# First attention of a two-layer vision tower: Q, K and V from one pass of split operands, rotation of q and k on VectorE

## What was changed

The weights Wq, Wk, Wv lie side by side, and weights, rows and biases are split into a high part (float32r) and a low part, so that a product is three single-pass products. All results of the projection come out as rows; biases enter as products with a row of ones. VectorE turns both k and q; q is then transposed by TensorE. ScalarE normalises by scale and bias, and writes the second normalised rows where GpSimd copied them before. GpSimd keeps the statistics alone. Logits use split operands too. The hardware loop becomes straight code, and most doubled buffers are single. The core of the diff:

```diff
@@ preparation (in the block of the tokenizer)
-                nc.gpsimd.tensor_copy(wqs0[:, :, 0::2], wq0[:, :, 1::2]).then_inc(c["swapped"], 1)
-                nc.gpsimd.tensor_copy(wqs0[:, :, 1::2], wq0[:, :, 0::2]).then_inc(c["swapped"], 1)
+                pool.wait_ge(c["high"], 3)
+                low_part(nc.gpsimd, wqkv[:, :, :], wqkvh[:, :, :], wqkvl[:, :, :]).then_inc(c["low"], 1)
...
+                high(nc.scalar, wqkv[:, :, :], wqkvh[:, :, :]).then_inc(c["high"], 1)
...
@@ TensorE
-                def project_q(b, slot):
-                    pe.wait_ge(s["xt_ready"], b + 1)
-                    for w, o in ((wq0, bank[1]), (wqs0, bank[2])):
-                        for m in range(KD):
-                            for k in range(KD):
-                                ins = nc.tensor.matmul(o[:, ROWS * m:ROWS * m + ROWS], w[:, k, P * m:P * m + P], xt0[slot][:, k, :],
-                                                       start=(k == 0), stop=(k == KD - 1))
-                    ins.then_inc(s["q_ps"], 1)
+                def project(b):
+                    pe.wait_ge(s["xl"], b + 1)
+                    for t in range(TPB):
+                        rows = slice(P * t, P * t + P)
+                        qk, v = kvbank[:, t, :], bank[1][:, D * t:D * t + D]
+                        nc.tensor.matmul(qk, ones0[:, :], brow[:, 0:2 * D], start=True, stop=False)
+                        nc.tensor.matmul(v, ones0[:, :], brow[:, 2 * D:3 * D], start=True, stop=False)
+                        for k in range(KD):
+                            x = (x0h[:, k, rows], x0l[:, k, rows])
+                            product(qk, x, (wqkvh[:, k, 0:2 * D], wqkvl[:, k, 0:2 * D]), False, k == KD - 1)
+                            ins = product(v, x, (wqkvh[:, k, 2 * D:3 * D], wqkvl[:, k, 2 * D:3 * D]), False, k == KD - 1)
+                    ins.then_inc(s["qkv_ps"], 1)
...
+                for b in range(B):
+                    values_by_keys(b)
+                    if b + 1 < B:
+                        turn_x(b + 1)
+                    turn_q(b)
+                    through_wo(b)
+                    if b + 1 < B:
+                        project(b + 1)
+                    if b >= 1:
+                        turn_x1(b - 1)
+                    attend(b)
+                    if b >= 1:
+                        logits_of(b - 1)
@@ VectorE
+                def x_low(b):
+                    dve.wait_ge(s["xh"], b + 1)
+                    low_part(nc.vector, by_chunk(bank[0]), x0h[:, :, :], x0l[:, :, :]).then_inc(s["xl"], 1)
+
+                def products(to1, to2, done, at):
+                    src = kvbank[:, :, at:at + D]
+                    nc.vector.tensor_tensor(to1[:, :, :], src, rope[:, 0, :, :], ALU.mult).then_inc(done, 1)
+                    nc.vector.tensor_tensor(to2[:, :, 0::2], src[:, :, 1::2], rope[:, 1, :, 0::2], ALU.mult).then_inc(done, 1)
+                    nc.vector.tensor_tensor(to2[:, :, 1::2], src[:, :, 0::2], rope[:, 1, :, 1::2], ALU.mult).then_inc(done, 1)
+
+                def turn_k(b):
+                    dve.wait_ge(s["qkv_ps"], b + 1)
+                    products(kt1, kt2, s["k_step"], D)
+                    dve.wait_ge(s["k_step"], 3 * b + 3)
+                    nc.vector.tensor_tensor(kr[:, :, :], kt1[:, :, :], kt2[:, :, :], ALU.add).then_inc(s["kr"], 1)
...
+                for b in range(B):
+                    if b >= 1:
+                        residual(b - 1)
+                    masked(b)
+                    if b + 1 < B:
+                        x_low(b + 1)
+                    if b == 0:
+                        statistics(*STATS[2])
+                    if b + 1 < B:
+                        turn_k(b + 1)
+                    if b >= 1:
+                        x1_low(b - 1)
+                    if b + 1 < B:
+                        turn_q(b + 1)
@@ ScalarE
+                def norm1(b):
+                    act.wait_ge(s["shift1"], b + 1)
+                    for t in range(TPB):
+                        at = b * TPB + t
+                        ins = nc.scalar.activation(xrow[:, at, :], hrow[:, at, :], ACT.Identity, bias=shift1[:, t:t + 1], scale=rstd1[:, t:t + 1])
+                    ins.then_inc(s["xn1"], 1)
...
+                for b in range(B):
+                    if b + 1 < B:
+                        x_high(b + 1)
+                    q_turned(b)
+                    if b >= 1:
+                        norm1(b - 1)
+                    g_rows(b)
+                    if b + 2 < B:
+                        norm0(b + 2)
+                    if b + 1 < B:
+                        v_rows(b + 1)
+                    if b >= 1:
+                        x1_high(b - 1)
+                    class_row(b)
+                    if b >= 1:
+                        logits_done(b - 1)
```

More of the change, by code:

```diff
@@ L257, in vit_tower_kernel @@
         kvc = sb("kvc", [1, 2 * D], scope=attn0)
-        c = {n: early_sem("c_" + n) for n in "nh swapped stat aggr var rstd xc0 xct_ps xct qc_ps qc kvc_ps kvc".split()}
-        l0_all = 16 * 14
+        c = {n: early_sem("c_" + n) for n in "nh zero hcb stat aggr var rstd xc0 xct_ps xct qc_ps qc kvc_ps kvc high low brow kv_high kv_low kv_rows".split()}
+        l0_all = 16 * 12
         tok = ExitStack()
@@ L344, in _ @@
                 nc.gpsimd.memset(nh16[:, :], -0.5).then_inc(c["nh"], 1)
+                for a in (brow, kc, vc):
+                    nc.gpsimd.memset(a.bitcast(F32)[:, :], 0.0).then_inc(c["zero"], 1)
                 pool.wait_ge(l0_in, l0_all)
-                nc.gpsimd.tensor_copy(wqs0[:, :, 0::2], wq0[:, :, 1::2]).then_inc(c["swapped"], 1)
-                nc.gpsimd.tensor_copy(wqs0[:, :, 1::2], wq0[:, :, 0::2]).then_inc(c["swapped"], 1)
+                nc.gpsimd.tensor_tensor(hcb[:, :], clsb[:, :], braw[:, 3 * D:4 * D], ALU.add).then_inc(c["hcb"], 1)
+                pool.wait_ge(c["high"], 3)
+                low_part(nc.gpsimd, wqkv[:, :, :], wqkvh[:, :, :], wqkvl[:, :, :]).then_inc(c["low"], 1)
+                low_part(nc.gpsimd, wg[:, :, :], wgh[:, :, :], wgl[:, :, :]).then_inc(c["low"], 1)
+                low_part(nc.gpsimd, braw[0:1, :], brow[0:1, :], blow[:, :]).then_inc(c["low"], 1)
                 pool.wait_ge(c["aggr"], 1)
@@ L355, in _ @@
                 nc.gpsimd.tensor_tensor(d1[:, :, 0, :], d1[:, :, 0, :], rep(f1[:, 0, :, 0], 2, P), ALU.mult).then_inc(s["scaled"], 1)
+                pool.wait_ge(c["kv_high"], 2)
+                for i, a in enumerate((kc, vc)):
+                    low_part(nc.gpsimd, kvc[:, D * i:D * i + D], a[0:1, :], kvlow[:, i, :]).then_inc(c["kv_low"], 1)
                 pool.wait_ge(s["a1_new"], 6)
@@ L514, in _ @@
                 nc.scalar.copy(c3[:, :, :, :].rearrange("p c b j -> p (c b j)"), bank[0][0:64, :]).then_inc(s["c3_done"], 1)
+                act.wait_ge(l0_in, l0_all)
+                act.wait_ge(c["zero"], 3)
+                high(nc.scalar, wqkv[:, :, :], wqkvh[:, :, :]).then_inc(c["high"], 1)
+                high(nc.scalar, wg[:, :, :], wgh[:, :, :]).then_inc(c["high"], 1)
+                high(nc.scalar, braw[0:1, :], brow[0:1, :]).then_inc(c["high"], 1)
+                act.wait_ge(mats_in, 16)
+                high(nc.scalar, mat("ones", 33), ones0[:, :]).then_inc(c["brow"], 1)
+                act.wait_ge(c["low"], 3)
+                high(nc.scalar, blow[:, :], brow[32:33, :]).then_inc(c["brow"], 1)
                 act.wait_ge(s["logit_done"], 1)
@@ L524, in _ @@
                     nc.scalar.mul(lh2[:, g, :, :].rearrange("p b j -> p (b j)"), kvbank[:, g, :], 0.25).then_inc(s["un2_done"], 1)
+                act.wait_ge(c["kvc"], 1)
+                for i, a in enumerate((kc, vc)):
+                    high(nc.scalar, kvc[:, D * i:D * i + D], a[0:1, :]).then_inc(c["kv_high"], 1)
+                high(nc.scalar, kvc[:, 0:D], kc[32:33, :]).then_inc(c["kv_rows"], 1)
+                high(nc.scalar, kvc[:, D:2 * D], vc[64:65, :]).then_inc(c["kv_rows"], 1)
+                act.wait_ge(c["kv_low"], 2)
+                high(nc.scalar, kvlow[:, 0, :], kc[64:65, :]).then_inc(c["kv_rows"], 1)
+                high(nc.scalar, kvlow[:, 1, :], vc[32:33, :]).then_inc(c["kv_rows"], 1)
         tok.close()
@@ L531, in vit_tower_kernel @@
         var0 = sb("var0", [P, NT], scope=scope)
+        neg0 = sb("neg0", [P, NT], scope=scope)
         rstd0 = sb("rstd0", [P, NT], scope=scope)
[L533 to L538, removed]
+        shift0 = sb("shift0", [P, NT], scope=scope)
+        xn0 = sb("xn0", [P, TPB, D], scope=scope)
+        x0h = sb("x0h", [P, KD, ROWS], F32R, scope=scope)
+        x0l = sb("x0l", [P, KD, ROWS], F32R, scope=scope)
         kt1 = sb("kt1", [P, TPB, D], scope=scope)
@@ L541, in vit_tower_kernel @@
         kr = sb("kr", [P, TPB, D], scope=scope)
+        qt1 = sb("qt1", [P, TPB, D], scope=scope)
+        qt2 = sb("qt2", [P, TPB, D], scope=scope)
+        qr = sb("qr", [P, TPB, D], scope=scope)
+        vb = sb("vb", [P, TPB, D], scope=scope)
```

(177 more changed lines are left out.)

256 lines of the change are left out of this document (71 added, 185 removed).

## The computation

```python
h = concat([cls_tok, L0_tok_ref(x)], axis=1)
h = h + L0_attn_ref(layernorm(h))
h = h + L0_ffn_ref(layernorm(h))           # top-1 of 8 experts by layernorm(h) @ wg

def L0_attn_ref(x):
    q, k, v = x @ Wq + bq, x @ Wk + bk, x @ Wv + bv     # (b, l, heads, 16)
    q, k = rope_apply(q, cos, sin), rope_apply(k, cos, sin)
    score = einsum('blhd,bmhd->bhlm', q, k) / sqrt(16)
    ctx = einsum('bhlm,bmhd->blhd', score, v)
    return ctx @ Wo + bo
```

## Where the time went without the edit

| What | Value |
|---|---|
| median of three runs | 823.62 us (821.22 to 825.57) |
| the profiled execution, and its span in the profile | 826.67 us, 824.8 us |
| mean granted TensorE clock | 0.874 |
| PE busy (share of the span) | 639.1 us (77%) |
| DVE, ACT, POOL busy | 504.2, 286.9, 217.5 us |
| window 125 to 135 us, in the attention's loop: PE, DVE, ACT, POOL busy | 9.04, 6.18, 1.12, 3.86 us of 10 |

### Its profile

How to read it: one execution, slowest core, us unless ns; L and a number is a source line. 1 busy time by engine, 2 the same in 40 slices (tenths; PEclk the granted TensorE clock), 3 DMA queues, 4 the chain that set the end, 5 groups by cost and what they waited for, 6 DMA issues and landing times. The chain is left out here.

```text
span 824.8 us, 11714 instructions
## 1 busy us (share of the span) xinstructions
PE 639.1 (77%) x3738; PEld 513.0 (62%) x3738; DVE 504.2 (61%) x1454; ACT 286.9 (35%) x664; POOL 217.5 (26%) x191
## 2 busy tenths in 40 slices
PE   0253699899774029999994485999999977999997
PEld 0021466667444029999994364778777856888786
DVE  4977455655414005554464487677667774799796
ACT  0000011111122015555452143455555553465563
POOL 1023334434312704446553732000001030000000
PEclk9655699988865559999998699899999998799999
DMA  8003800000000275654442200000000000000001
GB/s 298 11 0 142 273 1 2 0 0 0 0 1 1 99 228 139 188 154 137 138 155 94 77 27 2 1 2 0 0 0 0 0 2 1 1 0 27 14 14 51
DMA packets 34061, 46.98 MB, mean 57 GB/s; under 512 B 4066, under 2 KB 27316, under 8 KB 33896
## 3 DMA queue, kind: packets, MB, share of 16 engines
q1 hardware_dynamic: 32424, 42.31, 16.0%
q0 software_dynamic: 1600, 4.21, 1.6%
HBM read 34.89 MB, written 9.50 MB: 54 GB/s over the span
## 5 line engine op out<-in xcount | busy, mean ns | idle before, releaser
L1680 ACT ACTIVATE prob<-sx,low 128x129 f32<-128x129 f32 (+1 forms) x128 | 56.8, 446 | 49.9 <-DVE low L1508 49.9
L2143 PE MATMUL bank<-w,yt 128*128 128x256 f32 x256 | 60.3, 380 | 0.9 <-DVE yt L2010 0.7
L1508 DVE CUSTOM_DVE_ANT_0 sx<-bank,toeplitz 128x129 f32<-128x129 f32 (+1 forms) x128 | 38.3, 355 | 27.1 <-issue 19.0
L227 PE MATMUL bank<-w2h,htl 128*108 128x256 f32 x192 | 54.3, 283 | 0.0
L229 PE MATMUL bank<-w2h,hth 128*108 128x256 f32 x192 | 53.8, 280 | 0.0
L228 PE MATMUL bank<-w2l,hth 128*108 128x256 f32 x192 | 53.8, 280 | 0.0
L2143 PEld LDWEIGHTS bank<-w,yt 128*128 128x128 f32 x256 | 47.7, 189 | 9.2 <-DVE yt L2010 2.3
L222 POOL TENSOR_TENSOR w1l<-w,w1h 128x2048 fp32r<-128x2048 f32 x7 | 32.5, 4640 | 77.1 <-ACT w1h L219 77.1
L1202 ACT ACTIVATE hraw<-kvbank,b1t 128x324 f32<-128x324 f32 x64 | 33.9, 532 | 51.8 <-PE kvbank L229 47.0
L227 PE MATMUL kvbank<-xeh,w1l 128*128 128x324 f32 x128 | 43.1, 336 | 5.3 <-POOL w1l L222 2.7
L219 DVE CAST hth<-hraw 128x324 fp32r<-128x324 f32 x64 | 34.0, 540 | 14.3 <-ACT hraw L1202 13.5
(11 more groups left out here) (403 smaller groups left out, 1890.0 us busy)
## 6 DMA issues: line engine op xcount, KB each, us to landing
w<-in_L_ffn_W SPq DMA_DIRECT2D x16, 1024.0 KB, 7.9
xe<-expert_in SPq DMA_DIRECT2D x8, 324.0 KB
expert_in<-zrow SPq DMA_DIRECT2D x10, 256.0 KB
xrow<-in_x SPq DMA_DIRECT2D x2, 1024.0 KB, 7.6
xrow<-hrow SPq DMA_DIRECT2D x4, 512.0 KB
w<-in_L_ffn_w SPq DMA_DIRECT2D x2, 1024.0 KB, 8.6
out<-xrow SPq DMA_DIRECT2D x8, 256.0 KB
expert_out<-ys SPq DMA_DIRECT2D x8, 216.0 KB
```

The costliest lines, as they stand in the source:

```text
L227: nc.tensor.matmul(to, wl, xh, start=start, stop=False)
L1508: ins = nc.vector.tensor_tensor_reduce(sx[i][:, at:at + n], bank[1 + i][:, at:at + n], toeplitz[:, h, at:at + n], -0.125, 3e38, ALU.add, A ...
L1680: ins = nc.scalar.activation(prob[:, h, at:at + n], sx[i][:, at:at + n], ACT.Exp, bias=low[:, i, t:t + 1], scale=-1.0, accum_out=total[slo ...
L2143: ins = nc.tensor.matmul(bank[2 + t][:, 0:D], yt[p % 2][:, m, P * t:P * t + P], w2[:, m, :], start=False, stop=(m == KF - 1))
```

## Forecast, written ahead of the run

TensorE was taken to set the first attention's pace: 3.0 us less per image, 21 us over seven, plus some 3 us at the first image, minus a 4 us allowance, leaves 20 us. Predicted 804 us, range 793 to 816 us.

## Measured

Change in run time: -2.9%.

The kernel after takes 799.58 us (median of four runs, 798.09 to 803.54) against 824.6 us before (four runs too): 25 us less. The estimated ratio is 0.9712 with a 95% interval of 0.9683 to 0.974. The profiled execution took 798.09 us, the quickest of the four, and its span is 796.3 us. That is 28.5 us shorter than the profiled span before, more than the 25 us between the medians, as the profiled execution before (826.67 us) was longer than any of its four runs.

What follows compares the result with a forecast made beforehand.

Steps and rivals of the forecast that it cites:

- The pace of the loop: First attention, per image: 14 us expected instead of 16.97, 3.0 us less; seven periods give 21 us.
- 2.7 us of projection: First attention, per image: four-pass products of 8.1 us replaced by split operands of 5.4 us, about 2.7 us saved.
- 0.6 of K by V: First attention, per image: the class token's K-by-V product shrinks, saving about 0.6 us.
- 1.6 of waiting: First attention, per image: TensorE's 1.6 us wait for GpSimd's turned k mostly goes, since VectorE turns k.
- 1.2 of additions: First attention, per image: four transposes of q and the bias products add about 1.2 us.
- Both ends: Around the attention loop: some 3 us won on the first image's projection; 4 us allowed for splitting and longer statistics.
- The danger named: First attention: one buffer for two exposes turn-to-rotation chain; 3 us new waits, about 845 us; slower by over 0.5%: 0.06.

## Review

### Why the prediction was right, and where its terms were not

**The main cause.** In the new kernel TensorE sets the pace of the first attention: it waits for nothing from 113 to 192 us, and an image passes it in 13.93 us instead of 16.97. Seven images make 21.3 us of the 28.5 us by which the profiled span is shorter. Just over half of these 21.3 us can be had with one part of the change: with nothing but k's rotation moved from GpSimd to VectorE, TensorE lost its wait of about 1 us per image for k, the kernel before took 815.95 us instead of 824.88, an image 15.40 us, and the seven images 11.0 us less. The split operands are worth 1.16 us per image in the mean, 0.98 us from the third image on: with the projection of the new kernel put back to full float32, images took 15.09 us and the kernel 806.05 us. Between 15.40 and 15.09 lie the dropped product of the swapped Wq and everything else that the change brought.

**The pace of the loop held, in part by luck.** The forecast was 14 us per image, 3.0 us less, 21 us over seven. Measured: 13.93 us, 3.04, 21.3. But the forecast's terms (2.7 us of projection, 0.6 of K by V, 1.6 of waiting, less 1.2 of additions) add up to 3.7 us, and by starts they measure about 1.3 + 0.9 + 1.1 - 1.5 = 1.8 us. Between undisturbed images of both kernels the gain is 2.0 us (16.10 to 16.30 against 14.13 to 14.16 us). The other microsecond of the mean was in no term: four of the seven images of the old loop ran partly at the lower clock and took 17.00 to 18.32 us, some 5.5 us above that pace in all, and the first two images of the new loop are 1.5 us below theirs.

**The projection was mis-sized.** It was priced at 8.1 us before and 5.4 after, 2.7 us saved. The 5.4 was near the 5.57 measured. The 8.1 was a mean of busy time over eight images that held stretches of lower clock, and it counted the end of a group's last record, which overlaps the next product (3.60 us for K and V, where the next product starts after 3.43). At the full clock each q product takes 1.73 us and K and V take 3.43 us, 6.9 us in all by the starts in the old kernel with k's rotation on VectorE. The saving is about 1.3 us, half of what was put down. With the projection put back to full float32, a product of 512 columns takes 0.85 us, and a single pass of the split one 0.23 us. The Trainium skill, "FP8 and Floating Point Precision", section "TensorE Precision Notes", has true float32 as four passes; the traces' ratio of 3.7 is near that. The split saved 0.98 us of a projection of 6.55, and the larger part was the swapped copy's 1.73 us; the bias rows in the projection, 1.1 us by starts, took part of both back.

**The additions left out the logits.** They were put at 1.2 us, for q's transposes and the biases. The bias rows of the projection are in its 5.57 us already. Measured by starts, q's transposes take 0.43 us and the output product with its bias rows 2.46 against 1.92 us, 0.97 us together; the router's logits, which the sum left out, take 1.45 against 0.89 us. K by V, of which the class token's share was to give 0.6 us, gave more: the whole of it takes 1.15 against 2.08 us.

**The wait was shorter, and worth more than its own length.** The forecast took 1.6 us per image from a total of 12.6 us over eight waits. One of these, 4.6 us, was the first image's, ahead of the seven steps; within them it is 1.1 us in the mean, and 0.96 to 1.15 us in undisturbed images. But in the kernel before the granted clock was lower in some images, 1.2 instead of 2.4 GHz for a part of them, and four records of one product took 2.07 us instead of 1.13. With the wait gone the clock held at 1.00, in the kernel after from 95 to 195 us and in the old kernel with k's rotation on VectorE alone from 115 us on. This gain, unforeseen, filled what the projection lacked; why the clock fell isn't settled. The Trainium skill, "TensorE: Matmul & The Clock Gate", section "What's actually happening", names these two levels and reports that three measured kernels showed only these two. The values between, such as 0.66 over 5 us, are then mixtures in time.

**Fewer columns alone would not have paid.** The forecast had TensorE set the pace before the change too. At the full clock it did not: with the swapped product removed from the old kernel, the time fell by 6.7 us where 14 us of products had gone, and undisturbed images took 16.02 to 16.30 us as before; TensorE waited 1.86 us for the second normalised rows in the place of the product. With k's rotation on VectorE as well, 11.6 us came instead of 22. In the kernel after TensorE waits for nothing between 113 and 192 us: the second normalised rows come from ScalarE, and are needed only behind the whole projection. Which of these two moves cured that chain wasn't tried separately.

**Both ends were mis-sized.** The forecast was 3 us won at the first image and 4 us lost ahead of the loop and behind it, to the split and to a longer chain of statistics. The start of the attention's statistics did move back, by 4.7 us. But the way from there to the first masking is 6.6 us shorter (TensorE's first wait for k is 2.2 us instead of 4.6), and the tail from the last masking to the last logits is 4.5 us shorter instead of longer: TensorE's first wait there for the second normalised rows is 0.99 us instead of 3.35, the second 3.37 instead of 3.83. Together the ends gave 6.4 us where 1 us of loss was expected, 7.4 us more, which is more than the whole distance of 4.4 us from 804 to 799.58 us. The loss ahead of the loop was GpSimd's subtraction for the low parts: two of VectorE's dot products beside it last 2.98 and 2.37 us instead of 0.23. With the subtractions on VectorE no dot product was held up, and the statistics started 2.1 us earlier.

**The danger named was not met.** It was that one buffer instead of two would expose the chain from turn to rotation in every image. TensorE's waits in the loop are nil from 113 to 192 us, so VectorE and ScalarE fit behind its 13.93 us; from 115 to 130 us they are busy for 7.29 and 5.16 us of 15.

**Open.** Writing out the old loop, with nothing else, gave 5.8 us. Of that 2.8 us lie in the loop, where an image at full clock takes 0.2 to 0.4 us less; the rest is scattered. These gains are of single edits to the old kernel and overlap, so they can't be added up to the 25 us.

### What to carry to other kernels

Before removing work from the busiest engine, find what it would wait for next: here 1.73 us of products per image yielded nothing in undisturbed images, 0.4 to 0.7 us in the mean, as long as the next chain, over two other engines, was as long as before. Count passes at one clock level: a group's mean busy time mixes levels. And compare single images as well as means: four of seven images of the old loop took 17.00 to 18.32 us instead of 16.2, with a lower clock in them. When work is moved ahead of a loop onto GpSimd, look at what VectorE does beside it.

### What the runs showed of the hardware

- A VectorE operation with two inputs in SBUF that starts beside a GpSimd operation with two can stand until that one ends: 0.23 us became 2.98 us. The same was in the old loop: a strided product took 1.49 us beside GpSimd's 1.50 us, and 0.42 us with k's rotation wholly on VectorE. The timelines of the kernel before, GpSimd's and VectorE's:

```profile
127.86 1.50 POOL L621 TENSOR_TENSOR kt<-kvb,ropek 128x512 f32<-128x512 f32 x1 [2.48 <-DVE kvb L701]
```

```profile
127.82 0.42 DVE L703 TENSOR_TENSOR kt<-kvb,ropek 128x256 f32<-128x256 f32 x1
128.16 1.49 DVE L704 TENSOR_TENSOR kt<-kvb,ropek 128x256 f32<-128x256 f32 x1
```

  The first, begun 0.04 us before GpSimd's, is not slowed; the second, begun within it, ends 0.29 us after it. The Trainium skill, "SBUF — State Buffer", section "Who interferes with whom", tells of an exclusive hold on a shared pair of ports by whichever starts first; these records agree. Not every operation beside GpSimd is held, though: three other dot products, begun 0.06 to 0.56 us behind the recorded start of the long subtraction (at 40.84, 41.09 and 41.34 us), took 0.31 us each as in the kernel before.
- In the kernel before the granted clock fell in images in which the profile shows no wait of TensorE but that of about 1 us for k (0.96 us at 163.56, then 0.66 over 165 to 170 us). It did not fall from 113 to 200 us where TensorE waited 1.8 to 1.9 us in every image for normalised rows, in the old kernel with k's rotation on VectorE and without the swapped product. So the length of the gap alone doesn't tell it; what does is not settled here.
